# First layer: the four pieces of the output weights are rounded and split in units 6 to 8 of a group, not 7 to 9

## The chip, the cores and the metric

The program runs on one core of one Trainium2 chip. The core has five engines that work side by side, each through its own list of instructions in order: TensorE (PE) multiplies, VectorE (DVE), ScalarE (ACT) and GpSimd (POOL) do the elementwise work, and SyncE (SP) issues nearly all DMA transfers. They wait for one another only on semaphores. The metric is the device time of one execution in microseconds; the median of three runs of the kernel before is 3610.84 us (3608.48 to 3611.08).

## The reference, cut to what matters

Two layers, each `x + attention(xn) * silu(ffn(xn))`, for 2 batches of 1024 rows of 512. The change lies in the first layer's attention: 32 query heads in 8 groups of 4 share a key and a value head, heads are 128 wide, and keys closer than 128 positions are masked.

```python
q = (hidden_states @ Wq.T).reshape(B, S, H, D).transpose(0, 2, 1, 3)
...
q = q * cos + _rotate_half(q) * sin
...
scores = jnp.einsum('bhqd,bhkd->bhqk', q, k) / jnp.sqrt(jnp.asarray(D, q.dtype))
scores = jnp.where(band[None, None], -jnp.inf, scores)
attn = jax.nn.softmax(scores, axis=-1)
out = jnp.einsum('bhqk,bhkd->bhqd', attn, v)
out = out.transpose(0, 2, 1, 3).reshape(B, S, H * D)
return out @ Wo.T
```

## The kernel before

Every large product of the first layer is made of three matmuls (`hilo`, lines 233 to 235): each operand is held as a rounded part and a rest (`_hi`, `_lo`), ACT makes the first by a copy into the type fp32r, and DVE or POOL subtract it from the value for the second. 

The attention of a batch runs over 256 units `t`: a unit is one block of 128 query rows of one head, and 32 units make a group `g`, one key and value head with its four query heads. There are 16 groups in the run. PE's order within a unit is written out in one loop: the scores of unit t, perhaps an output projection (`oproj`), half of the product of probabilities and values for a pair of earlier units (`pv`), perhaps a lump, and the transposes of the probabilities of unit t-2. A lump is a projection of 512 rows into a query or key head of the next group (or a later one of this); ACT copies it from bank M into `raw`, two DMAs swap its halves into `swp`, POOL makes the rope from both in three instructions (lines 594 to 598), ACT rounds it, and POOL makes the rest (`q_rest`, line 604). `raw`, `swp` and `q_f` exist once. In all groups but the first the lumps stand in units 2, 5, 8, 11 and so on; in the first one in units 1, 3, 6, 9, 11.

Each projection `oproj(u)` takes the four heads of one row block, four times three matmuls into bank M with the weights `wo_hi`, `wo_lo`. The first one of a group stands in unit 10 and waits for all four pieces of the group's output weights (`w_ready` of piece 3); the last one of the group before stands in unit 6.

The weights come in items of 128 x 512 (`item_list`, line 282): a line of the list says in which unit an item is rounded (`w_hi` on ACT, line 1144) and split (`split_lo` on POOL, line 581). An item is loaded by SP into one of two buffers `w_st`, in the order of the list, once the item two before it has been split:

```python
need(sp, "w_ready", I0 + n - 1)
sp.dma_start(w_st[:, n % 2, :], ...).then_inc(s[f"w_loaded{n % 2}"], 16)
```

SP looks at its list unit by unit, and in each first does the swap of that unit's lump and then the loads whose time has come. ACT does the items of a unit as the last thing in that unit; for the output weights it waits first until the last projection of the group before has been done. POOL does, in each unit, `q_rest` of the lump of three units ago, then the items, then the rope of the lump of the unit before.

Of the kernel before, what the change touches and what calls it, by code (L numbers as in the profile page):

```python
# [40 lines left out]
def build(nc, a, out):  # L41

    ctx = ExitStack()
    with ctx:
# [237 lines left out]
        def item_list():  # L282

            out = [(None, "k", 0, 0)] + [(None, "q", 0, j) for j in range(GQ)] + [(1, "v", 0, 0), (2, "v", 0, 1)]
            for g in range(KV0):
                t = g * TG
                if g + 1 < KV0:
                    out.append((t + 5, "k", g + 1, 0))
                out += [(t + 7, "o", g, 0), (t + 7, "o", g, 1), (t + 8, "o", g, 2), (t + 9, "o", g, 3)]
                if g + 1 < KV0:  # L290
                    out += [(t + x, "q", g + 1, j) for j, x in enumerate((11, 13, 16, 19))]
                if g % 2 and g + 1 < KV0:
                    out += [(t + 28, "v", g + 1, 0), (t + 30, "v", g + 1, 1)]
            return out

        ITEMS = item_list()
        NI = len(ITEMS)
        ITEM_OF = {x[1:]: n for n, x in enumerate(ITEMS)}
# [1484 lines left out]
```

## Time and profile before

| | |
|---|---|
| median of three runs | 3610.84 us |
| the profiled execution, its own time | 3610.35 us |
| span of the profiled execution, first to last instruction | 3608.6 us |
| PE busy | 3361.4 us (93%) |
| ACT busy | 2363.4 us (65%) |
| DVE busy | 2295.1 us (64%) |
| POOL busy | 1258.1 us (35%) |
| share of PE in the chain that ended last | 82% |

Times in a timeline are microseconds from the start of the span. A busy time of PE is the modelled time of matmuls that overlap, so the distance between the starts of two matmuls tells more than the length of one. "Idle before" is the time for which the engine had nothing running before an instruction, and the name behind the arrow is what ended it; "issue" means that nothing the profile shows did. The clock of TensorE has two levels here, 1.2 and 2.4 GHz; the granted clock of a stretch is its mean as a share of 2.4. The first batch's groups begin at 120, 289, 445, 613, 769, 937, 1093 and 1261 us.

### The profile page before, as it was taken

The numbers are of one execution on the slowest core, as the hardware profiler recorded it, in microseconds if no ns is written. First come the engines' busy times: TensorE is split into PE (matmuls) and PEld (weight loads), VectorE is DVE, ScalarE is ACT, GpSimd is POOL, SyncE is SP. The second block draws the span as 40 slices with busy tenths as digits, with TensorE's granted clock in tenths as the row PEclk, the third lists the DMA queues.
The fourth block names the chain that finished last, engine by engine and source line by source line (L and its number), as shares of the span: only waits on it lengthen the run. The fifth ranks groups of instructions, "written<-read, shape, count | busy, mean of one in ns | idle before, by whom it ended". The sixth has DMA issues, their size and how long they took to land.

```text
span 3608.6 us, 57151 instructions
## 1 busy us (share of the span) xinstructions
PE 3361.4 (93%) x21024; PEld 2774.7 (77%) x21024; DVE 2295.1 (64%) x4837; ACT 2363.4 (65%) x4354; POOL 1258.1 (35%) x1431
## 2 busy tenths in 40 slices
PE   5899999999999997999878999999999999979998
PEld 3698989898898986744347989898898989866443
DVE  4566656666665676788455666566566656767883
ACT  2577767767776774177626777777677767732774
POOL 2443333424333321334134343434333343123331
PEclk8999999999999998899979999999999999987999
DMA  4211110101111110000022110101111110100001
GB/s 158 67 34 33 33 36 24 45 24 42 30 33 36 27 62 33 12 15 16 22 91 74 27 42 24 45 24 36 36 30 39 27 42 19 59 33 13 17 16 44
DMA packets 75959, 137.00 MB, mean 38 GB/s; under 512 B 14275, under 2 KB 14789, under 8 KB 75173
## 3 DMA queue, kind: packets, MB, share of 16 engines
q1 hardware_dynamic: 73316, 128.11, 12.6%
q10 hardware_dynamic: 2368, 5.24, 0.4%
q8 instruction: 171, 2.80, 0.3%
q14 instruction: 104, 0.84, 0.1%
HBM read 76.29 MB, written 9.83 MB: 24 GB/s over the span
## 4 chain that ended last, share of the span: by engine, by line
PE 82%; ACT 5%; issue 4%; DVE 4%; POOL 2%; DMA 1%; POOLq 0%; SPq 0%; DVEq 0%; ACTq 0%
PE psum L233 20%; PE psum L235 20%; PE psum L234 20%; PE psum L881 11%; PE psum L1033 4%; PE psum L1011 3%; ACT p L1314 3%; PE psum L992 2%; PE psum L1002 1%; PE psum L1046 1%; DVE nm L1655 1%; DVE junk L1652 1%; DMA pr_x<-in_x 0%; POOL k_st L651 0%; ACT o_st L1320 0%
## 5 line engine op out<-in xcount | busy, mean ns | idle before, releaser
L1520 DVE TENSOR_TENSOR pT_lo<-psum,pT_hi 128x512 fp32r<-128x512 f32 (+1 forms) x1024 | 591.3, 619 | 486.0 <-ACT pT_hi L1238 479.0
L1230 ACT ACTIVATE probs<-probs,stat 128x896 f32<-128x896 f32 x512 | 536.3, 1047 | 213.1 <-DVE stat L1512 212.1
L1224 ACT ACTIVATE probs<-psum,stat 128x896 f32<-128x896 f32 x512 | 519.0, 1014 | 87.3 <-DVE stat L1506 87.1
L1506 DVE TENSOR_REDUCE stat<-psum 128x1 f32<-128x896 f32 x512 | 558.7, 1091 | 17.6
L1238 ACT ACTIVATE pT_hi<-psum 128x512 fp32r<-128x512 f32 (+1 forms) x1024 | 500.4, 544 | 66.1 <-PE psum L881 61.0
L233 PE MATMUL psum<-pT_hi,v_lo 128*128 128x256 f32 x1792 | 499.8, 279 | 5.7 <-issue 5.7
L235 PE MATMUL psum<-pT_hi,v_hi 128*128 128x256 f32 x1792 | 499.5, 279 | 0.0
L234 PE MATMUL psum<-pT_lo,v_hi 128*128 128x256 f32 x1792 | 498.3, 278 | 0.0
L881 PE MATMUL psum<-ident,probs 128*128 128x128 f32 x3584 | 476.4, 273 | 0.2
L604 POOL TENSOR_TENSOR qT_lo<-q_f,qT_hi 128x512 fp32r<-128x512 f32 x128 | 167.6, 1310 | 878.8 <-ACT qT_hi L1155 878.8
L881 PEld LDWEIGHTS psum<-ident,probs 128*128 128x128 f32 x3584 | 409.7, 141 | 20.0 <-issue 0.6
L233 PE MATMUL psum<-kT_hi,qT_lo 128*128 128x512 f32 (+1 forms) x1024 | 416.7, 407 | 5.8 <-ACT probs L1224 5.8
L1314 ACT ACTIVATE p<-psum 128x512 f32<-128x512 f32 (+3 forms) x768 | 323.2, 501 | 145.3 <-PE psum L1011 143.3
L235 PE MATMUL psum<-kT_hi,qT_hi 128*128 128x512 f32 (+1 forms) x1024 | 377.0, 368 | 0.0
L234 PE MATMUL psum<-kT_lo,qT_hi 128*128 128x512 f32 (+1 forms) x1024 | 374.6, 366 | 0.0
L233 PEld LDWEIGHTS psum<-pT_hi,v_lo 128*128 128x128 f32 x1792 | 338.0, 189 | 12.4 <-issue 7.1
L234 PEld LDWEIGHTS psum<-pT_lo,v_hi 128*128 128x128 f32 x1792 | 337.5, 188 | 5.2
L235 PEld LDWEIGHTS psum<-pT_hi,v_hi 128*128 128x128 f32 x1792 | 338.8, 189 | 0.0
L1011 PEld LDWEIGHTS psum<-qTb,kT 64*128 64x128 f32 x768 | 122.8, 188 | 231.0 <-ACT p L1314 156.3
L1011 PE MATMUL psum<-qTb,kT 64*128 64x512 f32 (+3 forms) x768 | 245.9, 403 | 44.3 <-ACT p L1314 42.6
L1002 PE MATMUL psum<-kT,qTa 64*128 64x512 f32 (+3 forms) x768 | 253.0, 448 | 6.1 <-DVE nm L1655 3.6
L233 PE MATMUL psum<-wo_hi,oT_lo 128*128 128x512 f32 x512 | 209.1, 408 | 41.2 <-issue 39.4
(228 smaller groups left out, 6970.0 us busy)
## 6 DMA issues: line engine op xcount, KB each, us to landing
swp<-raw SPq DMA_DIRECT2D x320, 128.0 KB, 2.4
w_st<-in_wq SPq DMA_DIRECT2D x64, 256.0 KB, 2.6
w_st<-in_wo SPq DMA_DIRECT2D x64, 256.0 KB, 2.6
pr_x<-in_x SPq DMA_DIRECT2D x1, 4096.0 KB, 14.0
xn<-in_x ACTq DMA_DIRECT2D x2, 2048.0 KB, 9.5
w_st<-in_wk SPq DMA_DIRECT2D x16, 256.0 KB, 2.6
w_st<-in_wv SPq DMA_DIRECT2D x16, 256.0 KB, 2.6
g_scratch<-xn SPq DMA_DIRECT2D x2, 2048.0 KB, 8.4
```

The source lines that it names most:

```text
L233: pe.matmul(dst, ll, rh, start=start, stop=False)
L234: pe.matmul(dst, lh, rl, start=False, stop=False)
L235: return pe.matmul(dst, lh, rh, start=False, stop=stop)
L881: last = pe.matmul(psum[:, TA + i // 4, (i % 4) * P:(i % 4 + 1) * P], probs[:, t % 3, i * P:(i + 1) * P], ident[:], start=True, stop=True, ...
L1002: pe.matmul(psum[:, QM + n % NQM, 0:w], qTa[rows, p, i * P:(i + 1) * P], kT1[rows, g % 3, k0:k0 + w], start=True, stop=True).then_inc(s["q ...
L1011: pe.matmul(psum[:, KM + n % NKM, 0:w], kT1[rows, g % 3, i * P:(i + 1) * P], qTb[rows, 2 * (g % 2) + j // 2, q0:q0 + w], start=True, stop= ...
L1224: act.activation(probs[:, t % 3, :], psum[:, 2 * (t % 2):2 * (t % 2) + 2, :] .rearrange("p a n -> p (a n)")[:, 0:KEYS], ACT.Exp, bias=stat ...
L1230: act.activation(probs[:, t % 3, :], probs[:, t % 3, :], ACT.Copy, scale=stat[:, 2, t % 4:t % 4 + 1])\
L1238: act.activation(pT_hi[:, (t // 2) % 2, 4 * k:4 * k + n, (t % 2) * P:(t % 2 + 1) * P], psum[:, TA + k, 0:n * P].rearrange("p (k n) -> p k ...
L1314: act.activation(p1[:, c % 3, j, 0:w], psum[:, KM + n % NKM, 0:w], ACT.Exp).then_inc(s["km_exp"], 1)
L1506: dve.tensor_reduce(stat[:, 0, t % 4:t % 4 + 1], psum[:, 2 * (t % 2):2 * (t % 2) + 2, :] .rearrange("p a n -> p (a n)")[:, 0:KEYS], AX.X, ...
L1520: dve.tensor_tensor(pT_lo[dst], psum[:, TA + k, 0:n * P].rearrange("p (k n) -> p k n", k=n), pT_hi[dst].bitcast(F), ALU.subtract).then_inc ...
```

## The change

The four pieces of a group's output weights stand one unit earlier in the list of items: pieces 0 and 1 in unit 6, piece 2 in unit 7, piece 3 in unit 8.

```diff
@@ -286,7 +286,7 @@
                 t = g * TG
                 if g + 1 < KV0:
                     out.append((t + 5, "k", g + 1, 0))
-                out += [(t + 7, "o", g, 0), (t + 7, "o", g, 1), (t + 8, "o", g, 2), (t + 9, "o", g, 3)]
+                out += [(t + 6, "o", g, 0), (t + 6, "o", g, 1), (t + 7, "o", g, 2), (t + 8, "o", g, 3)]
                 if g + 1 < KV0:
                     out += [(t + x, "q", g + 1, j) for j, x in enumerate((11, 13, 16, 19))]
                 if g % 2 and g + 1 < KV0:
```

The lists of PE and DVE stay as they were. On POOL, in units 5 to 9 of the second group (the same in all but the first), `wkv_lo` is the key item, the rows 594 to 598 are a rope, `qT_lo` is `q_rest`, and `wo_lo` are the four pieces. Before:

```order
L581 TENSOR_TENSOR wkv_lo<-w_st,wkv_hi 128x512
L594 TENSOR_TENSOR q_f<-raw,cosT 128x512
L596 TENSOR_TENSOR swp<-swp,sinT 128x512
L598 TENSOR_TENSOR q_f<-q_f,swp 128x512
L581 TENSOR_TENSOR wo_lo<-w_st,wo_hi 128x512 x2
L604 TENSOR_TENSOR qT_lo<-q_f,qT_hi 128x512
L581 TENSOR_TENSOR wo_lo<-w_st,wo_hi 128x512 x2
L594 TENSOR_TENSOR q_f<-raw,cosT 128x512
```

Pieces 0 and 1 stood behind the rope of unit 5's lump, and pieces 2 and 3 behind `q_rest`. Now, in the same place:

```order
L581 TENSOR_TENSOR wkv_lo<-w_st,wkv_hi 128x512
L581 TENSOR_TENSOR wo_lo<-w_st,wo_hi 128x512 x2
L594 TENSOR_TENSOR q_f<-raw,cosT 128x512
L596 TENSOR_TENSOR swp<-swp,sinT 128x512
L598 TENSOR_TENSOR q_f<-q_f,swp 128x512
L581 TENSOR_TENSOR wo_lo<-w_st,wo_hi 128x512
L604 TENSOR_TENSOR qT_lo<-q_f,qT_hi 128x512
L581 TENSOR_TENSOR wo_lo<-w_st,wo_hi 128x512
L594 TENSOR_TENSOR q_f<-raw,cosT 128x512
```

Pieces 0 and 1 have gone ahead of the rope and piece 2 ahead of `q_rest`; the rope is behind two pieces. On ACT, from the end of unit 7 to the end of unit 8 of the same group (`probs` is the softmax, `oT_hi` and `pT_hi` are copies out of PSUM, `raw` the lump's, `qT_hi` the rounded query), before:

```order
L1144 ACTIVATE wo_hi<-w_st 128x512 x2
L1230 ACTIVATE probs<-probs,stat 128x896
L1224 ACTIVATE probs,stat<-psum,stat 128x896
L1246 ACTIVATE oT_hi<-psum 128x256
L1149 ACTIVATE raw<-psum 128x512
L1238 ACTIVATE pT_hi<-psum 128x4x128
L1238 ACTIVATE pT_hi<-psum 128x3x128
L1155 ACTIVATE qT_hi<-q_f 128x512
L1144 ACTIVATE wo_hi<-w_st 128x512
```

The two pieces at the top were 0 and 1, the one at the foot was piece 2. Now:

```order
L1144 ACTIVATE wo_hi<-w_st 128x512
L1230 ACTIVATE probs<-probs,stat 128x896
L1224 ACTIVATE probs,stat<-psum,stat 128x896
L1246 ACTIVATE oT_hi<-psum 128x256
L1149 ACTIVATE raw<-psum 128x512
L1238 ACTIVATE pT_hi<-psum 128x4x128
L1238 ACTIVATE pT_hi<-psum 128x3x128
L1155 ACTIVATE qT_hi<-q_f 128x512
L1144 ACTIVATE wo_hi<-w_st 128x512
```

The one at the top is piece 2, the one at the foot piece 3; pieces 0 and 1 stand at the end of unit 6, with four instructions between them and the top. On SP the load of the next group's first query item has moved from behind unit 8's swap to a place ahead of it (in the first group the loads of the first two stand ahead of unit 9's swap).

## Rows read from the trace of the kernel before

**Rows 1.** The page: line, instruction, busy us, mean ns, idle us before, what ended it.

```profile
L233 PE MATMUL psum<-kT_hi,qT_lo 128*128 128x512 f32 (+1 forms) x1024 | 416.7, 407 | 5.8 <-ACT probs L1224 5.8
...
L233 PE MATMUL psum<-wo_hi,oT_lo 128*128 128x512 f32 x512 | 209.1, 408 | 41.2 <-issue 39.4
```

**Rows 2.** Timeline of PE, third group, unit 10: start, length, instruction, idle before.

```profile
500.65 0.34 PE L235 MATMUL psum<-kT_hi,qT_hi 128*128 128x384 f32 x1
503.41 0.57 PE L233 MATMUL psum<-wo_hi,oT_lo 128*128 128x512 f32 x1 [2.43 <-issue]
...
507.82 0.28 PE L233 MATMUL psum<-pT_hi,v_lo 128*128 128x256 f32 x1
```

**Rows 3.** Timeline of PE, third group, unit 6.

```profile
482.37 0.34 PE L235 MATMUL psum<-kT_hi,qT_hi 128*128 128x384 f32 x1
482.54 0.39 PE L233 MATMUL psum<-wo_hi,oT_lo 128*128 128x512 f32 x1
...
485.27 0.28 PE L233 MATMUL psum<-pT_hi,v_lo 128*128 128x256 f32 x1
```

**Rows 4.** Timeline of PE, eighth group, unit 10.

```profile
1304.85 0.34 PE L235 MATMUL psum<-kT_hi,qT_hi 128*128 128x384 f32 x1
...
1310.44 0.28 PE L233 MATMUL psum<-pT_hi,v_lo 128*128 128x256 f32 x1
```

**Rows 5.** Windows: stretch, length, busy PE, PEld, DVE, ACT, POOL, granted clock, DMA.

```profile
335.00:343.00 8.00, 7.55 (x36) 6.50 (x36) 2.10 (x5) 2.46 (x5) 4.11 (x4) 0.79 0.10 35
...
1307.00:1315.00 8.00, 7.38 (x48) 6.79 (x49) 3.61 (x8) 3.53 (x7) 4.31 (x4) 1.00 0.01 2
...
3089.00:3097.00 8.00, 7.35 (x34) 6.37 (x35) 2.04 (x4) 2.59 (x6) 4.31 (x4) 0.79 0.00 0
```

**Rows 6.** Timeline of POOL, third group, units 5 to 9.

```profile
484.08 1.29 POOL L581 TENSOR_TENSOR wkv_lo<-w_st,wkv_hi 128x512 fp32r<-128x512 f32 x1
...
487.95 1.29 POOL L598 TENSOR_TENSOR q_f<-q_f,swp 128x512 f32<-128x512 f32 x1
492.90 2.56 POOL L581 TENSOR_TENSOR wo_lo<-w_st,wo_hi 128x512 fp32r<-128x512 f32 x2 [3.66 <-ACT wo_hi L1144]
497.74 1.30 POOL L604 TENSOR_TENSOR qT_lo<-q_f,qT_hi 128x512 fp32r<-128x512 f32 x1 [2.28 <-ACT qT_hi L1155]
499.00 1.28 POOL L581 TENSOR_TENSOR wo_lo<-w_st,wo_hi 128x512 fp32r<-128x512 f32 x1
502.04 1.27 POOL L581 TENSOR_TENSOR wo_lo<-w_st,wo_hi 128x512 fp32r<-128x512 f32 x1 [1.75 <-ACT wo_hi L1144]
```

**Rows 7.** Timeline of ACT, third group, units 6 to 8.

```profile
486.97 0.98 ACT L1238 ACTIVATE pT_hi<-psum 128x512 fp32r<-128x512 f32 x2
488.87 1.05 ACT L1230 ACTIVATE probs<-probs,stat 128x896 f32<-128x896 f32 x1 [0.92 <-DVE stat L1512]
...
492.19 1.16 ACT L1144 ACTIVATE wo_hi<-w_st 128x512 fp32r<-128x512 f32 x2
...
495.68 0.60 ACT L1149 ACTIVATE raw<-psum 128x512 f32<-128x512 f32 x1
...
497.54 0.64 ACT L1144 ACTIVATE wo_hi<-w_st 128x512 fp32r<-128x512 f32 x1
```

**Rows 8.** The page: DMA issues, KB each, median us to landing.

```profile
w_st<-in_wo SPq DMA_DIRECT2D x64, 256.0 KB, 2.6
```

**Rows 9.** Timelines of POOL, ACT and PE, first group, units 6 to 10.

```profile
165.40 1.29 POOL L604 TENSOR_TENSOR qT_lo<-q_f,qT_hi 128x512 fp32r<-128x512 f32 x1 [2.50 <-ACT qT_hi L1155]
...
169.01 1.16 ACT L1144 ACTIVATE wo_hi<-w_st 128x512 fp32r<-128x512 f32 x2
170.05 1.05 ACT L1230 ACTIVATE probs<-probs,stat 128x896 f32<-128x896 f32 x1
...
171.92 0.36 PE L233 MATMUL psum<-pT_hi,v_lo 128*128 128x256 f32 x1 [0.23 <-issue]
...
180.98 0.47 PE L233 MATMUL psum<-wo_hi,oT_lo 128*128 128x512 f32 x1 [2.70 <-issue]
```

## Prediction

> **What bounds the kernel now.** I read the page first, then the timeline of TensorE (PE) around the projections, then the windows for its granted clock, then the timelines of POOL and ACT in the same places. On the page PE is the engine to look at: its first attention products (weights `kT_hi`, `qT_lo`) were idle 5.8 us in all before 1024 instructions, so in the first layer's attention PE is nearly always fed, and what shortens PE's own line there shortens the run. One group breaks the pattern: the first matmul of the output projection (`wo_hi`, `oT_lo`) was idle for 41.2 us, 39.4 of them put down to "issue" [rows 1]. The timeline shows where. There are 16 groups of 32 units in the run (8 KV heads, 2 batches), and each has one wait of 2.43 us (2.70 in the first group of each batch) before the projection in its unit 10: 14 x 2.43 + 2 x 2.70 = 39.4. That is all of it.
>
> What ends the wait is read from POOL: the subtraction that makes the last piece of `wo_lo` runs from 502.04 to 503.31, and PE starts at 503.41 [rows 2, 6]. The other thing that the projection needs, an empty bank M, was there at 496.28, when ACT had copied `raw` [rows 7]. So piece 3 of the output weights is late, by 2.4 us, once a group.
>
> **What one wait costs.** From the start of the last score matmul to the start of the first matmul after the projection, the projection of unit 6 in the same group takes 485.27 - 482.37 = 2.90 us [rows 3]. The one in unit 10 takes 507.82 - 500.65 = 7.17 us [rows 2], 4.27 more, though the wait itself is only 2.43. The rest is mostly the clock: in the 8 us from the wait's end the granted clock was 0.79 in 13 of the 16 groups, which is 2.4 GHz with a stretch at 1.2 in it, and 1.00 in the other three, at 181, 1307 and 2119 us ([rows 5] has the first and the last of the 13, and one of the three). In one of those three the same distance is 1310.44 - 1304.85 = 5.59 us, 2.69 over the plain one [rows 4]. So a wait alone costs 2.69, and a wait that the clock follows costs 4.27. The sum over the run: 13 x 4.27 + 3 x 2.69 + 2 x 0.27 (the longer wait of the first groups) = 64.1 us.
>
> The Trainium skill, in "TensorE: Matmul & The Clock Gate", section "HAM oscillation — how this bites in real kernels", lets the clock fall for idle times longer than these waits; by that rule the slow stretches would have another cause and would outlive the wait, and the sum would be 16 x 2.69 + 0.54 = 43.6. The trace speaks against it: 13 of 16 waits are followed by a slow stretch. I keep 64.1 and hold the other as a rival.
>
> **What the change moves, and whether piece 3 is then in time.** No instruction is added or removed. ACT rounds pieces 0 and 1 at the end of unit 6, piece 2 in unit 7 and piece 3 in unit 8; POOL subtracts in the same units. I walk through the third group of the first batch (the one of the rows).
>
> Unit 6. ACT ends its two copies of the transposes at 487.95 and is then idle until 488.87 [rows 7]; the two roundings (1.16 us together) now stand here, to about 489.1, so they push what follows by some 0.2 us. They may not start before the last projection of the previous group, but PE does that one in the same unit, from 482.5 to 485.3 [rows 3], 2.7 us earlier. Piece 1 has to be loaded first: its buffer is free when POOL has ended `wkv_lo` at 485.37 [rows 6], and a load of these weights takes 2.6 us from issue to landing [rows 8], so 488.0. POOL then does pieces 0 and 1 (2.56 us) from about 488.6 to 491.2. Before, it did the rope of the query lump first, from the end of `wkv_lo` to 489.24, the end of its third instruction [rows 6]; that rope, 3.91 us, now runs from 491.2 to 495.1. This is the real price of the move: the rope ends 5.9 us later. Who waits for it? ACT's next copy into `raw`, which ran at 495.68 [rows 7], because the buffer is read by the rope. So 0.6 us are left, and the cost is nothing; without that cover every microsecond goes into ACT and then into PE.
>
> Unit 7. The load of piece 2 goes out when POOL has ended piece 0, at 489.9, and lands at 492.5. ACT gets there at 492.3, where it started the two roundings before [rows 7]. It now does one of them instead of two: a wait of some 0.3 us against 0.5 us less work. The bounds are -0.5 and +1.1 us (the first group, below); I take 0, since the row of this group is the nearer one. POOL subtracts piece 2 behind the rope, 495.1 to 496.4. SP's queue has one load of `wq` now ahead of the swap of the next lump; that load waits for piece 2, 496.4, and the swap could start at 496.3, so it loses 0.1 us; the rope that needs it starts only after 500.3.
>
> Unit 8. ACT rounds piece 3 where it rounded piece 2, 497.54 to 498.18 [rows 7], and POOL subtracts it where it subtracted piece 2, behind `qT_lo`: 499.00 to 500.28 [rows 6]. Its load went out behind piece 1, at 491.2, and even at 3 us has landed by 494.3. PE would start the projection at 500.65 + 0.17 = 500.8 (0.17 is the step from the last score matmul to the projection where nothing waits, 482.37 to 482.54 [rows 3]). 500.28 plus the 0.1 us that PE took after POOL before is 500.4. The wait goes, with about 0.4 us to spare, and with nothing else in unit 10 late: the copy of `raw` was done 4 us earlier. The other groups but the first show the same distances, the wait being 2.43 in all 14.
>
> The first group of a batch is tighter, since it has no lump in unit 8. There POOL ends `qT_lo` at 166.7, pieces 0 and 1 take it to 169.2, and the load of piece 2, issued at 168.0, lands at 170.6. ACT is ready for it at 169.0, where it used to round two pieces, so it stands still until 170.6, and its next instruction comes 0.5 us after that, at 171.1, where it came at 170.05 [rows 9]. Behind it in ACT's order is the copy of `oT_hi`, for which PE already waited before 171.92 (0.23 us) [rows 9]. So PE loses 1.1 us there, in two groups: 2.2 us. Its wait before the projection goes as in the others: POOL's piece 3 follows the rope, 176.5 to 177.8, and PE's scores of unit 10 end 1.1 us later than the 178.3 of before (180.98 less its wait of 2.70 [rows 9]).
>
> Sum: 64.1 - 2.2 = 61.9 us. The profiled execution took 3610.35 us (its span is 3608.6, with 1.75 around it), the median of the three runs is 3610.84: 0.01% apart, nothing. 3610.35 - 61.9 = 3548.5, so I say 3549.
>
> **Rivals.**
> (a) The move is too small: the rope, now in front of pieces 2 and 3, runs late by more than the spare 0.4 to 0.6 us, and PE still waits about 1 us in each group, half of the waits still followed by a slow stretch: 16 x 1.0 + 8 x 1.58 = 28.6 of the 64.1 are kept, 3577. For it speaks how small the spare time is; against it that the landing times and the POOL times (1.26 to 1.30 us each) hardly vary in the trace.
> (b) The slow stretches are not the waits' doing and stay: 13 x 1.58 = 20.5 kept, 3569. Against it stands that at 181, 1307 and 2119 the wait alone came without one.
> (c) Slower than before: the rope becomes the wait. If POOL gets to it only after a further landing (2.6 us) and one more rope's length (3.91), ACT's copy of `raw` waits 6.5 - 0.6 = 5.9 us, and with it the copies of the transposes that PE needs next; that decides from 4.9 us of delay on (4.27 + 0.6). In 14 groups it is 14 x (5.9 - 4.27) = 23 us above the time before, 3633. For it: POOL's rope does move behind two waiting instructions. Against it: both waits end early in unit 6 by the rows above.
> (d) Nothing happens, because the projection waits for something that is not piece 3: 3610. Against it: 0.1 us between POOL's end and PE's start, and 6.7 us since the other condition.
>
> **How the numbers follow.** Forecast 0.79, (a) 0.09, (b) 0.06, (c) 0.03, (d) 0.03. The forecast's own range is 3544 to 3556: the -0.5 and +1.1 us of unit 7 in 14 groups would be -7 and +15, but they reach PE only past the spare time, and I allow a third to a half of them. To hold the time 8 times in 10, with most of (a) and (b), the range is 3543 to 3577. Faster by over 0.2% (7 us, about what a measurement of this kernel can tell from no change) are the forecast, (a) and (b): 0.94; within 0.2% is (d): 0.03; slower is (c): 0.03.
>
> **What the profile afterwards would show.** Right: the idle time before `wo_hi`, `oT_lo` falls from 41.2 us to under 5; the granted clock is 1.00 in the 8 us from each unit 10; POOL shows two `wo_lo` before the rope, one behind it, and the last behind `qT_lo`; the first group shows ACT idle about 1.4 us before the rounding of piece 2, ended by the load, and PE 1.1 us more before the first `pT_hi`, `v_lo` of unit 9. Wrong: an idle time of PE of 0.5 us or more before the projection in most groups (a), a clock below 1.00 without an idle time before it (b), or ACT waiting for POOL before the copy of `raw` in unit 8 (c).

## Result and the profile after

The changed kernel took 3548.17 us (median of 4 runs, 3546.72 to 3552.03); the kernel before took 3610.96 us beside it (4 runs, 3608.48 to 3612.31). The ratio is 0.983, with a 95% interval of 0.9818 to 0.9841: 62.8 us less, where 61.9 were predicted (3549 for the time).

The first view is again the table of groups, for PE alone (busy time, mean ns of one, idle time before them and what ended it).

```profile
L233 PE MATMUL psum<-pT_hi,v_lo 128*128 128x256 f32 x1792 | 499.2, 279 | 7.7 <-issue 7.7
L233 PE MATMUL psum<-wo_hi,oT_lo 128*128 128x512 f32 x512 | 200.1, 391 | 1.9 <-DVE oT_lo L1526 1.9
```

The 39.4 us put down to "issue" before the output projection [rows 1] are gone; the 1.9 us that are left, ended by DVE, are what was not "issue" before. The other group, `pT_hi`, `v_lo`, has 7.7 us of idle time: 2.5 of them are a wait in the first group of each batch (below), and 5.2 are four short waits at the ends of the two passes through the attention, which were there before.

The timeline of PE shows the place itself, the third group, unit 10 (the last score matmul, the first matmul of the projection, the first matmul behind it).

```profile
493.95 0.34 PE L235 MATMUL psum<-kT_hi,qT_hi 128*128 128x384 f32 x1
494.13 0.39 PE L233 MATMUL psum<-wo_hi,oT_lo 128*128 128x512 f32 x1
...
496.86 0.28 PE L233 MATMUL psum<-pT_hi,v_lo 128*128 128x256 f32 x1
```

From the score to the work after the projection it is 496.86 - 493.95 = 2.91 us. Before it was 7.17 here [rows 2], and 2.90 at an undisturbed place [rows 3]. So the projection in unit 10 now runs like any other. Its first matmul takes 0.39 us, where it took 0.57 behind the wait.

The windows give the granted clock in the 8 us around unit 10 (length, busy PE, PEld, DVE, ACT, POOL, clock, DMA share, GB/s), in the second, eighth and last group of the run.

```profile
330.00:338.00 8.00, 8.00 (x52) 7.35 (x51) 6.05 (x12) 5.60 (x10) 3.69 (x3) 1.00 0.14 36
...
1276.00:1284.00 8.00, 8.00 (x52) 7.30 (x50) 5.80 (x12) 5.81 (x11) 4.22 (x4) 1.00 0.00 0
...
3031.00:3039.00 8.00, 8.00 (x54) 7.35 (x53) 6.05 (x12) 5.79 (x10) 3.87 (x4) 1.00 0.00 0
```

The clock is 1.00 in all 16 such windows, three of which stand here; before it was 0.79 in 13 of them [rows 5]. PE is busy for all 8 us, with 52 to 54 matmuls in the three windows, where the two slow windows of [rows 5] have 34 and 36.

The timeline of POOL answers to [rows 6]: the third group, units 5 to 10.

```profile
477.37 1.30 POOL L581 TENSOR_TENSOR wkv_lo<-w_st,wkv_hi 128x512 fp32r<-128x512 f32 x1
481.85 2.54 POOL L581 TENSOR_TENSOR wo_lo<-w_st,wo_hi 128x512 fp32r<-128x512 f32 x2 [3.18 <-ACT wo_hi L1144]
484.35 1.29 POOL L594 TENSOR_TENSOR q_f<-raw,cosT 128x512 f32<-128x512 f32 x1
...
486.97 1.30 POOL L598 TENSOR_TENSOR q_f<-q_f,swp 128x512 f32<-128x512 f32 x1
488.22 1.29 POOL L581 TENSOR_TENSOR wo_lo<-w_st,wo_hi 128x512 fp32r<-128x512 f32 x1
491.04 1.30 POOL L604 TENSOR_TENSOR qT_lo<-q_f,qT_hi 128x512 fp32r<-128x512 f32 x1 [1.53 <-ACT qT_hi L1155]
492.29 1.29 POOL L581 TENSOR_TENSOR wo_lo<-w_st,wo_hi 128x512 fp32r<-128x512 f32 x1
```

Two pieces now stand ahead of the rope, one behind it, and the last one runs straight on from `qT_lo`, with no wait in brackets. It ends at 492.29 + 1.29 = 493.58, and PE starts at 494.13: 0.55 us later, of which 0.1 is the step that PE took after POOL before. The rope ends at 486.97 + 1.30 = 488.27.

The timeline of ACT answers to [rows 7]: the same group, units 6 to 8.

```profile
480.28 0.98 ACT L1238 ACTIVATE pT_hi<-psum 128x512 fp32r<-128x512 f32 x2
481.14 1.16 ACT L1144 ACTIVATE wo_hi<-w_st 128x512 fp32r<-128x512 f32 x2
482.18 1.04 ACT L1230 ACTIVATE probs<-probs,stat 128x896 f32<-128x896 f32 x1
...
486.05 0.63 ACT L1144 ACTIVATE wo_hi<-w_st 128x512 fp32r<-128x512 f32 x1 [0.45 <-DMA w_st<-in_wo]
...
488.98 0.60 ACT L1149 ACTIVATE raw<-psum 128x512 f32<-128x512 f32 x1
```

The two roundings fill the time in which ACT stood still before (0.92 us ahead of `probs`), and the next `probs` starts right behind them. The rounding of piece 2 waits 0.45 us for its load. The copy of `raw` comes at 488.98, 0.71 us after the rope that reads the old `raw` has ended, and does not wait.

The first group of a batch is the one place that got worse. Its timeline on ACT, unit 7:

```profile
169.97 0.63 ACT L1144 ACTIVATE wo_hi<-w_st 128x512 fp32r<-128x512 f32 x1 [1.43 <-DMA w_st<-in_wo]
170.51 1.03 ACT L1230 ACTIVATE probs<-probs,stat 128x896 f32<-128x896 f32 x1
171.44 0.36 ACT L1246 ACTIVATE oT_hi<-psum 128x256 fp32r<-128x256 f32 x1
```

And on DVE and PE, where the matmuls of unit 9 follow (they wait until ACT and then DVE have copied the earlier product out of PSUM, so for `oT_lo`):

```profile
171.84 0.42 DVE L1526 TENSOR_TENSOR oT_lo<-psum,oT_hi 128x256 fp32r<-128x256 f32 x1 [1.64 <-ACT oT_hi L1246]
172.37 0.35 PE L233 MATMUL psum<-pT_hi,v_lo 128*128 128x256 f32 x1 [1.27 <-issue]
```

ACT stands still for 1.43 us until the load of piece 2 has landed, its copy of `oT_hi` and DVE's `oT_lo` come later by it (171.84 + 0.42 = 172.26), and PE, which starts at 172.37, waits 1.27 us where it waited 0.23 [rows 9]. The second batch has the same with 1.23 us.

### The profile page after: what moved, and what is told of

It is laid out like the page before. It is cut to its first block, busy times and chain, and to the rows that moved or that the text cites. A ratio compares the mean times of both kernels' runs of the same rounds, so it can differ in the third digit from the quotient of the medians.

```text
span 3550.3 us, 57151 instructions
## 1 busy us (share of the span) xinstructions
PE 3341.1 (94%) x21024; PEld 2763.0 (78%) x21024; DVE 2294.4 (65%) x4837; ACT 2364.5 (67%) x4354; POOL 1257.3 (35%) x1431
## 4 chain that ended last, share of the span: by engine, by line
PE 83%; ACT 5%; DVE 4%; issue 3%; POOL 2%; DMA 1%; POOLq 0%; SPq 0%; DVEq 0%; ACTq 0%
PE psum L233 20%; PE psum L235 20%; PE psum L234 20%; PE psum L881 11%; PE psum L1033 4%; PE psum L1011 3%; ACT p L1314 3%; PE psum L992 2%; PE psum L1002 1%; PE psum L1046 1%; DVE nm L1655 1%; DVE junk L1652 1%; DMA pr_x<-in_x 0%; POOL k_st L651 0%; ACT o_st L1320 0%
## 5 line engine op out<-in xcount | busy, mean ns | idle before, releaser
L1652 DVE CUSTOM_DVE_ANT_0 junk<-psum,mask_q 128x512 bf16<-128x512 f32 (+3 forms) x512 | 224.7, 485 | 25.6 <-PE psum L1002 25.5
```

## The experiments

Five of the six differ from the kernel before, or from the changed one, in the lines shown; the other is the changed kernel once more. The runs of the kernel before were 3609.94 us (median of 19) beside the first four, and 3611.42 us (median of 9) beside the last two.

**Piece 3 left in unit 9.** Pieces 0 to 2 are moved as in the change, the last one is not.

```
-                out += [(t + 6, "o", g, 0), (t + 6, "o", g, 1), (t + 7, "o", g, 2), (t + 8, "o", g, 3)]
+                out += [(t + 6, "o", g, 0), (t + 6, "o", g, 1), (t + 7, "o", g, 2), (t + 9, "o", g, 3)]
```

> Pieces 0, 1 and 2 stand as in the changed kernel (units 6, 6, 7), piece 3 alone goes back to unit 9. Theory (only the time of piece 3 counts, and the move of the others is worth nothing by itself): the wait of 2.4 us in unit 10 is back in every group, the clock falls behind most of them, and the 1.1 us in the first groups stay: 3611 + 2 = about 3613 us. Rival (the gain comes from pieces 0 to 2, whose place decides when the rope and the copies around it run): near 3548 us, or in between.

Measured: 3602.29 us (10 runs), ratio 0.9982 with an interval of 0.9973 to 0.9991. Nearly all of the gain is gone, as expected, but the time is some 11 us under the number expected. In the table of groups of PE all the waits are back:

```profile
L233 PE MATMUL psum<-wo_hi,oT_lo 128*128 128x512 f32 x512 | 206.2, 403 | 41.1 <-issue 39.3 <-DVE oT_lo L1526 1.9
```

They are as long as before, 2.42 us in 14 groups and 2.70 in two, 39.3 in all. What differs is the clock. The windows behind the waits of the third and the fourth group:

```profile
504.00:512.00 8.00, 7.93 (x39) 6.89 (x40) 2.32 (x6) 2.26 (x5) 3.72 (x3) 0.79 0.10 33
...
660.00:668.00 8.00, 7.86 (x49) 7.18 (x50) 3.76 (x7) 3.37 (x6) 3.83 (x4) 1.00 0.09 33
```

After the third group's wait the clock falls, after the fourth group's equally long wait it does not. In this profile 8 of the 16 waits are followed by a slow stretch, where it was 13 before. Five fewer, at 1.58 us each, are 7.9 us, which is most of the 11. So the waiting belongs to piece 3 alone, and moving the other three pieces takes none of it away. In this profile the two passes through the attention are 5.9 us shorter than before, about the 7.9 us of fewer slow stretches less the first groups' loss; that is most of the 7.7 us by which the median lies below the kernel before. Why fewer of the waits were followed here is not known.

**Piece 3 alone, one unit earlier.** The first three pieces stay where they were.

```
-                out += [(t + 7, "o", g, 0), (t + 7, "o", g, 1), (t + 8, "o", g, 2), (t + 9, "o", g, 3)]
+                out += [(t + 7, "o", g, 0), (t + 7, "o", g, 1), (t + 8, "o", g, 2), (t + 8, "o", g, 3)]
```

> Pieces 0 and 1 stay in unit 7 and piece 2 in unit 8 as before; piece 3 alone moves, to unit 8 behind piece 2. By the rows of before POOL then ends piece 3 at about 501.55 where PE would start at 500.82: a wait of 0.7 to 0.8 us is left in each group. Theory (the clock falls behind a wait of 2.4 us, but not behind one this short): 0.8 us in 14 groups and 0.6 in two are lost and no slow stretch comes, and the 1.1 us of the first groups are not lost: 3611 - 64 + 12 = about 3559 us. Rival (any wait at this place brings a slow stretch): 13 x 1.6 us more, about 3580 us.

Measured: 3560.58 us (4 runs), ratio 0.9862, 0.9848 to 0.9877. Most of the gain (49 of 63 us) comes with this one number of the table. The timeline of POOL in the third group shows why not all of it:

```profile
491.20 1.30 POOL L604 TENSOR_TENSOR qT_lo<-q_f,qT_hi 128x512 fp32r<-128x512 f32 x1 [2.29 <-ACT qT_hi L1155]
492.45 2.52 POOL L581 TENSOR_TENSOR wo_lo<-w_st,wo_hi 128x512 fp32r<-128x512 f32 x2
```

Pieces 2 and 3 both stand behind `qT_lo` now, and end at 494.97. PE would have started at 494.11 + 0.17 = 494.28, 0.7 us earlier:

```profile
494.11 0.34 PE L235 MATMUL psum<-kT_hi,qT_hi 128*128 128x384 f32 x1
495.08 0.47 PE L233 MATMUL psum<-wo_hi,oT_lo 128*128 128x512 f32 x1 [0.63 <-issue]
...
497.92 0.28 PE L233 MATMUL psum<-pT_hi,v_lo 128*128 128x256 f32 x1
```

The distance from the score to the work behind the projection is 3.81 us, 0.9 over the 2.91 of the changed kernel. Times 14, and 0.7 in each of the two first groups, that is 14 us; the first groups' new wait of unit 9 does not come here, which gives 2.2 back. 12 us over the changed kernel is what was measured. The clock in this kernel's windows:

```profile
495.00:503.00 8.00, 7.92 (x49) 7.21 (x50) 5.38 (x11) 4.79 (x10) 3.78 (x3) 1.00 0.20 62
```

It is 1.00 in all 16: a wait of 0.6 us was never followed by a slow stretch. So the earlier places of pieces 0 to 2 are worth the last 12 us, by taking piece 2 out of the way of piece 3 (one subtraction of POOL, 1.26 us).

**The wait filled.** The table is that of the kernel before. While PE waits for piece 3, it does ten matmuls into the free bank M, whose results are overwritten.

```
                     if u % NT == 0:
+                        m_free()
+                        for _ in range(10):
+                            pe.matmul(bank(M), xT_hi[:, 0, 0:P], xT_hi[:, 1, 0:512], start=True, stop=True)
                         pe.wait_ge(s["w_ready"], I0 + ITEM_OF["o", u // NT, GQ - 1] + 1)
```

> The kernel before, with the wait left as it is, but PE does ten matmuls of 512 columns into the bank that the projection overwrites afterwards, ahead of the wait for piece 3 (10 x 0.22 to 0.23 us = 2.2 to 2.3 us of the 2.4). The result of these matmuls is not used. Theory (the slow stretch follows because PE did nothing for 2.4 us, and it costs 1.58 us each time): the projection starts when it did, no slow stretch follows, and 13 x 1.58 = 20.5 us are gained: about 3590 us. Rival (the slow stretches belong to the place or come by themselves): 3611 us, with the granted clock at 0.79 in the 8 us after the wait as before.

Measured: 3589.88 us (4 runs), ratio 0.9944, 0.9929 to 0.9959: 20.1 us less than the kernel before, by adding 160 matmuls. The windows of the third and of the fourteenth group:

```profile
501.00:509.00 8.00, 7.89 (x50) 6.85 (x49) 3.60 (x8) 3.52 (x7) 4.45 (x4) 1.00 0.14 35
...
2749.00:2757.00 8.00, 7.89 (x50) 7.12 (x50) 3.73 (x7) 3.41 (x6) 3.91 (x4) 1.00 0.13 36
```

The clock is 1.00 in all 16. The output weights come no earlier than before, so the rest of the work waits as long (504.56 - 498.96 = 5.60 us over the projection, against 5.59 at a wait without a slow stretch [rows 4]); only PE's own idleness is gone:

```profile
498.96 0.34 PE L235 MATMUL psum<-kT_hi,qT_hi 128*128 128x384 f32 x1
...
504.56 0.28 PE L233 MATMUL psum<-pT_hi,v_lo 128*128 128x256 f32 x1
```

```profile
L233 PE MATMUL psum<-wo_hi,oT_lo 128*128 128x512 f32 x512 | 202.0, 394 | 4.2 <-DVE oT_lo L1529 1.9 <-POOL wo_lo L581 0.8
```

In the trace the gain sits in unit 10 of the 13 groups that had a slow stretch, 1.5 to 1.6 us in each, and no other unit changes by over 0.15 us. Thus the 20.1 us are the clock's part of the gain (13 x 1.58 = 20.5 in the prediction), and what remains up to 3548, about 42 us, is the plain waiting less the first groups' loss (16 x 2.69 + 0.5 - 2.2 = 41.3). The slow stretches are thus the doing of waits of 2.4 us. The rule of the Trainium skill named in the prediction ("TensorE: Matmul & The Clock Gate", section "HAM oscillation — how this bites in real kernels") has the clock fall for longer idle times than these. Here the measurement decides against it: 13 of 16 waits were followed by a slow stretch, and with the waits filled none was.

**One unit earlier still.** All four pieces one unit ahead of the changed kernel's places.

```
-                out += [(t + 6, "o", g, 0), (t + 6, "o", g, 1), (t + 7, "o", g, 2), (t + 8, "o", g, 3)]
+                out += [(t + 5, "o", g, 0), (t + 5, "o", g, 1), (t + 6, "o", g, 2), (t + 7, "o", g, 3)]
```

> All four pieces one unit earlier than in the changed kernel: 5, 5, 6, 7. Theory (ACT may not round piece 0 before PE has done the last projection of the group before, which stands in unit 6, so ACT now stands still at the end of unit 5 until then, and for piece 1 until its load has landed, some 5 us in all, and the copy of oT_hi behind it makes PE wait in unit 7 for about 3 us, with a slow stretch behind many of these waits): most of the gain is lost again, 3600 us (3575 to 3630); the wait in unit 10 is gone. Rival (earlier is simply safer): 3548 us or less.

Measured: 3611.69 us (10 runs), ratio 1.0002, 0.9993 to 1.0012. All of the gain is lost, 12 us more than the likeliest number expected and within the range given. The wait before the projection is gone here too; another stands in its place, on PE's line of groups:

```profile
L233 PE MATMUL psum<-pT_hi,v_lo 128*128 128x256 f32 x1792 | 504.8, 282 | 49.5 <-issue 49.5
```

The timeline of ACT in the third group, units 5 and 6, shows where it comes from:

```profile
484.38 0.64 ACT L1144 ACTIVATE wkv_hi<-w_st 128x512 fp32r<-128x512 f32 x1
487.29 0.63 ACT L1144 ACTIVATE wo_hi<-w_st 128x512 fp32r<-128x512 f32 x1 [2.27 <-PE psum L235]
489.68 0.63 ACT L1144 ACTIVATE wo_hi<-w_st 128x512 fp32r<-128x512 f32 x1 [1.76 <-DMA w_st<-in_wo]
490.22 1.03 ACT L1230 ACTIVATE probs<-probs,stat 128x896 f32<-128x896 f32 x1
```

And the timeline of PE and DVE, the last matmul of the previous group's projection, DVE's `oT_lo` of an earlier product, and PE's first product of unit 7:

```profile
486.80 0.39 PE L235 MATMUL psum<-wo_hi,oT_hi 128*128 128x512 f32 x1
...
492.53 0.42 DVE L1526 TENSOR_TENSOR oT_lo<-psum,oT_hi 128x256 fp32r<-128x256 f32 x1 [4.61 <-ACT oT_hi L1246]
...
493.06 0.55 PE L233 MATMUL psum<-pT_hi,v_lo 128*128 128x256 f32 x1 [2.82 <-issue]
```

At the end of unit 5 the old output weights are still in use. ACT stands still for 2.27 us until PE's last projection with them has ended (486.80 + 0.39 = 487.19), and then 1.76 us for the load of the next piece. The buffer for that came free when POOL had ended `wkv_lo`, and a load takes 2.6 us [rows 8]:

```profile
485.82 1.30 POOL L581 TENSOR_TENSOR wkv_lo<-w_st,wkv_hi 128x512 fp32r<-128x512 f32 x1
```

485.82 + 1.30 + 2.6 = 489.7, and ACT's rounding starts at 489.68. Behind that in ACT's order are the softmax and the copy of `oT_hi`, from which DVE makes `oT_lo`. PE's next product waits for this as in the first groups above: DVE ends at 492.53 + 0.42 = 492.95, and PE starts at 493.06, after 2.82 us of standing still. The idle time is 41.8 us over that of the changed kernel, and the clock is slower too (0.962 in the mean of the run, 0.966 there): 10 of the 14 waits of 2.8 to 3.6 us are followed by a slow stretch. Together the two passes through the attention take 64.9 us more than in the changed kernel. This is rival (c) of the prediction in another place: work in an engine's order ahead of what the bound needs. It waits for PE and a load, and not for the rope.

**The changed kernel again.** No edit; it is the measure for the last experiment.

> The changed kernel once more, beside the next one. Theory: about 3548 us (3545 to 3553), no wait before the projection of unit 10, no slow stretch behind it, 1.1 us lost in unit 9 of the first group of each batch. Rival: none; it is the measure for the next run.

Measured: 3547.57 us (5 runs), ratio 0.9826, 0.9813 to 0.984. The first groups' waits are 1.32 and 1.22 us.

**Another order in the first group.** Only there the third piece goes to unit 8, beside the fourth.

```
-                out += [(t + 6, "o", g, 0), (t + 6, "o", g, 1), (t + 7, "o", g, 2), (t + 8, "o", g, 3)]
+                out += [(t + x, "o", g, j) for j, x in enumerate((6, 6, 8, 8) if g == 0 else (6, 6, 7, 8))]
```

> The changed kernel, but in the first group of each batch piece 2 stands in unit 8 beside piece 3 (6, 6, 8, 8), so that ACT meets no load that has not landed at the end of unit 7. Theory: ACT's idle time of 1.4 us before the rounding of piece 2 and PE's wait of 1.2 to 1.3 us in unit 9 go in both first groups, no wait comes back before the projection of unit 10 (POOL ends piece 3 about a microsecond before PE wants it): 1.1 to 1.5 us less in each of two groups, 2 to 3 us in all, which the times can hardly tell (0.08%), but the trace can. Rival (piece 3 is now late in the first groups): a wait of 0.5 to 1 us in unit 10 there, and no gain.

Measured: 3546.65 us (4 runs), ratio 0.9823, 0.981 to 0.9836. The waits of the first groups are gone, on ACT's timeline and from PE's line of groups:

```profile
167.61 0.23 ACT L1224 ACTIVATION_READ_ACCUMULATOR probs<-psum,stat 128x1 f32 x1
168.07 1.04 ACT L1230 ACTIVATE probs<-probs,stat 128x896 f32<-128x896 f32 x1 [0.23 <-DVE stat L1512]
...
171.11 1.16 ACT L1144 ACTIVATE wo_hi<-w_st 128x512 fp32r<-128x512 f32 x2
```

```profile
L233 PE MATMUL psum<-pT_hi,v_lo 128*128 128x256 f32 x1792 | 498.6, 278 | 5.2 <-issue 5.2
```

ACT goes on to `probs` without waiting for the load, and rounds both pieces a unit later, without a wait. The step of unit 9 (from its first score matmul to that of unit 10) is 6.11 us where it was 7.68 and 7.62, so these two places have 3 us less. The spans of the two profiles differ by only 1.2 us (3545.8 and 3544.6), as they also differ outside the attention. In the times this is 0.9 us of the median, with overlapping intervals: shown in the trace, not in the time. It is the best version of the seven by its median, and ahead of the changed kernel by less than the measurement can tell.

## Why the prediction was right, step by step

- **The wait is for piece 3.** Shown. With the other three moved and this one left, all 39.3 us of waiting stay; with this one moved alone, 49 of the 63 us come.
- **What a wait costs: 2.69 us, and 4.27 with the clock; 64.1 in all.** Shown by its parts. Every unit 10 is plain now. From its first score matmul to that of unit 11, the timeline of PE has 4.21 to 4.28 us less in twelve groups, 4.49 in the one that had both the longer wait and a slow stretch, 2.68 in two and 2.92 in the first: 63.8 in all. The filled wait measured the clock's part at 20.1 us against 20.5 in the sum. That is 12.7 stretches at 1.58 us, so the single execution in which the 13 were counted was a usual one; this could not be known beforehand, as the number comes out otherwise in another kernel with the same waits (8). That the waits cause the slow stretches, and so that rival (b) is wrong, rested on three groups out of 16 beforehand; now it rests on a run in which only the idleness was taken away.
- **Unit 6: the rope 5.9 us later, 0.6 us before anybody needs it.** Right: counted from the first score matmul of unit 6 (481.25 before, 474.55 now) the rope ends 5.7 us later, 0.71 us are left before the copy of `raw`, and it does not wait.
- **Unit 7: a wait of 0.3 us for the load of piece 2, worth nothing.** It was 0.45 us, and cost nothing: in these groups only unit 10 changes its length by over 0.15 us.
- **Unit 8: piece 3 ready 0.4 us before PE wants it.** 0.55 us from POOL's end to PE's start, 0.45 after the 0.1 us that the forecast takes off as well. The half microsecond was the thinnest point of the forecast, and rival (a) was its price; piece 3 alone, where POOL has one subtraction more (1.26 us) ahead of it, shows what lies on the other side: 0.63 us of waiting in a group and 12 us in the run.
- **The first groups lose 1.1 us each, 2.2 in all.** Right in place, cause and size: the wait grew from 0.23 to 1.27 us, the step of unit 9 from 6.58 to 7.67 and 7.62 us, and in the first batch ACT's 1.43 us for the load of piece 2 stand before it (about 1.4 among the signs; the walk itself gives 170.6 - 169.0 = 1.6).
- **Net 61.9 us.** 62.8 in the medians. From the first score matmul of a pass to that of its last unit, the two passes took 2541.5 us before and 2479.6 now, 61.9 less: the sum is right in the place that it speaks of. That the medians agree to 0.9 us is closer than the runs lie together (3546.72 to 3552.03), and so in part luck. The profiled execution (3552.03 us, its span 3550.3) is the slowest of its four runs and 58.3 us of span below before; a second profile of the same kernel has a span of 3545.8, 62.8 below. The difference between those two is outside what the change touches: their passes agree to 0.1 us.
- **Rivals.** (a) did not come, but stands half a microsecond away; (b) and (d) are refuted by the filled wait and by the row of the projection. (The 6.7 us named against (d) are 7.0 by the rows, 503.31 - 496.28; nothing rests on the difference.) (c), by the rope, did not come; the kernel with everything a unit earlier shows that its mechanism (a wait put in front of ACT's own work) is real there, and takes back all of the gain.

## What to carry to other kernels

When a bound engine waits once in each group for a piece that another engine prepares, find which piece ends the wait, and move that one together with whatever stands between it and its place; then reckon the spare time of everything that it is put in front of. Earlier is not better without end: the place is bounded below by the last use of the buffer and by the next load, and an engine that reaches the step before either is free stands still with all its later work behind it. Price a short wait of TensorE by the distance between instructions on both sides of it, as the idle time alone (2.43 us) can be little more than half of what it costs (4.27).

## What was not expected of the hardware

Whether a wait of 2.4 us is followed by a stretch at 1.2 GHz is not settled by its length. Before, 13 of 16 were; with piece 3 alone left late, 8 of 16, of the same lengths; with all pieces a unit earlier still, 10 of 14 of 2.8 to 3.6 us. None of the 16 waits of 0.4 to 0.7 us was followed by one, and none of the four of 1.2 to 1.3 us in the first groups of the changed kernel and its repetition. But a wait of 1.64 to 1.65 us, which stands at the end of the first pass in every kernel here, was followed by one in four of the eight profiles, that of the changed kernel among them (PE's row, and the window from there):

```profile
1366.47 0.40 PE L233 MATMUL psum<-pT_hi,v_lo 128*128 128x256 f32 x1 [1.64 <-issue]
...
1366.00:1374.00 8.00, 7.53 (x39) 7.05 (x40) 3.37 (x6) 1.76 (x4) 0.00 (x0) 0.79 0.00 0
```

So the four waits of 1.2 to 1.3 us do not show that a wait well under 2.4 us is safe. What decides stays open. It sets a bound on how well such a kernel's time can be told beforehand: each stretch is worth 1.58 us, so 8 or 13 of them are 8 us apart. That is more than the 0.2% by which the chances were reckoned, and the missed number of the first experiment is of this kind.
